# Attention with a feed-forward layer: TensorE loads the flag of the general path after the last two results

### What is the reference?

```
x = x + attention(layernorm(x), ctx)      # 8 heads of 128, softmax over 77 keys
x = x + ffn(layernorm(x))
ffn(x): shared = square(relu(x @ Ws1)) @ Ws2
        logits = x @ Wr;  top 2 of 8 experts, rw = softmax(top 2 values)
        prob   = trunc(rw on the chosen experts)     # 0 unless one weight rounds to 1
        return shared + sum over experts of prob * expert(x)
```

### What does the change do?

TensorE waits until both results of the last two tiles are written, ahead of its wait for the flag, the load and the branch.

```diff
@@ -618,6 +618,7 @@
             late_rows(LAST)
             late_rows(LAST + 1)
 
+            pe.wait_ge(y_late, 2)
             pe.wait_ge(flag_ready, 1)
             any_open = pe.value_load(flag[0:1, 0:1], min_val=0, max_val=1)
             with pe.If(any_open > 0):
```

### What does the profiler show before the change?

The page is one execution under the profiler, slowest core; times in us unless marked ns, Lnnn a source line. Parts: engine busy times, 40 slices in busy tenths (PEclk is TensorE's granted clock), DMA queues, the critical chain, the costliest instruction groups (busy, mean ns, idle before and its releaser), DMA issues.

```text
span 114.3 us, 3001 instructions
## 1 busy us (share of the span) xinstructions
PE 107.2 (94%) x827; PEld 102.6 (90%) x827; DVE 93.1 (81%) x311; ACT 80.4 (70%) x336; POOL 66.0 (58%) x106
## 2 busy tenths in 40 slices
PE   6998999999999899999999999999999999999920
PEld 6997999899998799999999999999999999999510
DVE  1039888468889899999999999999999999898630
ACT  4007926995937979797886979697887979884400
POOL 2005825956371965775677577757657882479050
PEclk9999999999999999999999999999999999999997
DMA  3999999950000020041005002200500040022340
GB/s 90 300 306 395 429 380 408 414 232 6 0 6 0 0 92 3 6 147 37 0 0 184 0 0 89 95 0 0 184 0 0 30 153 0 3 92 92 129 146 6
DMA packets 6392, 12.72 MB, mean 111 GB/s; under 512 B 624, under 2 KB 3184, under 8 KB 6256
## 3 DMA queue, kind: packets, MB, share of 16 engines
q1 hardware_dynamic: 6096, 12.36, 29.7%
q10 hardware_dynamic: 288, 0.26, 0.7%
HBM read 8.42 MB, written 2.10 MB: 92 GB/s over the span
## 4 chain that ended last, share of the span: by engine, by line
PE 77%; POOL 6%; DVE 5%; issue 4%; ACT 4%; POOLq 1%; ACTq 0%; DVEq 0%
PE s_ps L422 7%; PE s_ps L424 7%; PE s_ps L423 7%; PE o_ps L422 6%; PE o_ps L423 6%; PE o_ps L424 6%; PE g_ps L483 6%; PE f_ps L500 4%; PE f_ps L554 4%; PE o_ps L493 3%; POOL rstd L855 3%; PE s_ps L391 3%; PE s_ps L416 2%; PE g_ps L436 2%; DVE pt_lo L939 1%
## 5 line engine op out<-in xcount | busy, mean ns | idle before, releaser
L676 ACT ACTIVATE probs<-s_ps,neg_max,rstd 128x77 f32<-128x77 f32 x112 | 42.8, 439 | 7.6 <-DVE neg_max L914 7.6
L804 POOL TENSOR_TENSOR probs<-probs,recip 128x308 f32<-128x308 f32 x27 | 19.1, 706 | 21.3 <-DVE recip L920 21.2
L422 PE MATMUL o_ps<-u_hi,pt_hi 128*128 128x256 f32 (+1 forms) x80 | 23.8, 297 | 0.0
L676 ACT ACTIVATION_READ_ACCUMULATOR probs<-s_ps,neg_max,rstd 128x1 f32 x112 | 22.6, 202 | 0.0
L424 PE MATMUL o_ps<-u_lo,pt_hi 128*128 128x256 f32 (+1 forms) x80 | 22.4, 280 | 0.0
L423 PE MATMUL o_ps<-u_hi,pt_lo 128*128 128x256 f32 (+1 forms) x80 | 22.4, 280 | 0.0
L422 PE MATMUL s_ps<-a_hi,xt_hi 128*128 128x308 f32 x64 | 22.0, 344 | 0.0
L424 PE MATMUL s_ps<-a_lo,xt_hi 128*128 128x308 f32 x64 | 19.5, 304 | 0.0
L423 PE MATMUL s_ps<-a_hi,xt_lo 128*128 128x308 f32 x64 | 19.4, 303 | 0.0
L422 PEld LDWEIGHTS o_ps<-u_hi,pt_hi 128*128 128x128 f32 (+1 forms) x80 | 15.1, 188 | 0.1
L423 PEld LDWEIGHTS o_ps<-u_hi,pt_lo 128*128 128x128 f32 (+1 forms) x80 | 15.1, 189 | 0.0
(11 more groups left out here) (172 smaller groups left out, 253.5 us busy)
## 6 DMA issues: line engine op xcount, KB each, us to landing
xt_sb<-in_xt_p SPq DMA_DIRECT2D x4, 512.0 KB, 12.2
x_sb<-in_x_p SPq DMA_DIRECT2D x4, 512.0 KB, 13.0
x_sb<-x_tr SPq DMA_DIRECT2D x7, 256.0 KB, 2.4
out<-y_sb SPq DMA_DIRECT2D x6, 256.0 KB, 2.3
wqt_sb<-in_wq_p SPq DMA_DIRECT2D x4, 256.0 KB, 6.0
wo_sb<-in_wo_p SPq DMA_DIRECT2D x1, 1024.0 KB, 10.1
wk_sb<-in_wk_p SPq DMA_DIRECT2D x1, 512.0 KB, 3.8
wv_sb<-in_wv_p SPq DMA_DIRECT2D x1, 512.0 KB, 8.2
```

The source lines that it names most:

```text
L422: pe.matmul(out_ap, hi, rhs_hi, start=first, stop=False)
L676: e = act.activation(probs_of(t)[:, par, h * TK:(h + 1) * TK], s_ps[:, 2 * par + half, (h - half * H // 2) * TK:(h - half * H // 2 + 1) * TK],
L804: pool.tensor_tensor(rows, rows, recip[:, par, hs].unsqueeze(2).broadcast_to([P, H // 2, TK]), ALU.mult).then_inc(probs_ready, 1)
```

### How long did it take before?

| | before |
|---|---|
| time, median of 3 runs | 116.31 us (116.25 to 116.41) |
| profiled execution: time, span | 116.1 us, 114.3 us |
| TensorE busy | 107.2 us (94% of the span) |
| VectorE, ScalarE, GpSimd busy | 93.1, 80.4, 66.0 us |
| last matmuls (line 594) | start 108.75 us |
| last results (line 979) | start 108.62 and 109.49 us |
| SyncE's wait for the stores, ahead of line 375 | 2.7 us |
| SyncE's branch (line 375) | 113.9 us |
| closing semaphores of the engines | 114.1 to 114.2 us |

### Did it help?

Run time went down by 1.3%.

The kernel after takes 114.77 us (median of 6), the kernel before 116.28 us in the same comparison. The ratio is 0.9867, 95% interval 0.9832 to 0.9903: 1.3% faster, about 1.5 us. One execution of each kernel (116.69 us after, 118.47 us before) was in a slower state; it counts in the medians and not in the ratio.

The account below looks back on a forecast made before the run. The prediction took the kernel to be bound by the wait for its last store, not arithmetic. Landing it at about 112.1 us rather than 113.9 gave 116.31 - 1.8 = 114.5 us; it predicted 114.6 us, range 114.2 to 115.9.

Parts of the forecast that it names:

- Whose fetch it is: Tail: the fetch, about 1 us behind TensorE's branch (348 ns from 109.6 us), was taken for that branch's.
- One DMA engine held, stores behind it: Last stores: the fetch's single packet holds one DMA engine about 1.7 us; its share of the stores queues behind.
- How far things move: TensorE's tail: load, branch and fetch move back by 1.2 us, to 110.0, 110.8 and about 111.7 us.
- The sum: Whole kernel: 116.31 - 1.8 = 114.5 us, with the likeliest case put at 114.6 us.
- The term for the store: SyncE's last store: lands 1.9 to 2.3 us after its issue, at about 112.1 us rather than 113.9.
- The way to slower: Closing barrier: TensorE needs the fetched code, and the later fetch ends after today's store, for 116.7 us; chance of slower 0.06.
- the half gain: Program end: it also needs the fetch, which runs until 113.4 us; only about half a microsecond gained, 115.8 us.

### Why was the prediction right, and where its steps were off?

**The main cause.** The change is worth about 1.5 us because an instruction fetch that comes with TensorE's branch no longer runs ahead of the last stores. In the kernel before it began at 110.6 us, among them, as one packet of 0.02 MB that held one DMA engine for 10.7% x 16 x 1 us = 1.7 us; nine packets each of ScalarE's and SyncE's last stores followed only after 112.2 us, and SyncE's store landed 3.9 us after its issue. In the kernel after it began at 112.2 us, behind the last packet, and the store landed after 1.8 us. With the matmuls that the branch jumps over left out, and the branch as early as before, there was no such fetch, the store landed after 1.8 us and the kernel took 114.06 us; with the same cut and the change's wait, 114.12 us. With the fetch in place and a wait for only one of the results, the store again took 3.9 us and the kernel 115.94 us. The kernel before took 116.13 us beside these three runs.

**Whose fetch it is.** The prediction took it for that of TensorE's branch, from a lag of about 1 us. Right: it moved with that branch, from 110.6 to 112.2 us, and was gone when TensorE's matmuls behind the branch were left out.

**One DMA engine held, stores behind it.** The prediction had one DMA engine held by the fetch, with its share of the stores queued behind. Right as far as the packets' counts and times tell, but only SyncE's half was seen. The prediction read ScalarE's two stores as landed after 1.9 us; nine of ScalarE's packets in fact began between 112.2 and 113.2 us. All these stores count up one semaphore, and the landings are read from its counts, so the late part was put down to the store that was issued last. The Trainium skill, "DMA: Bandwidth & Descriptors", section on queues, rings and completion order, says that a DMA engine takes turns between queues and switches only at a packet's end. The trace agrees as far as it shows it: one packet of 0.02 MB, and what stood behind it came only after its 1.7 us, ScalarE's nine packets first and then SyncE's.

**How far things move.** The prediction had the load at 110.0, the branch at 110.8 and the fetch at 111.7 us; measured were 110.4, 111.2 and 112.2. Most of that is the last result itself, 0.35 us later in the profiled execution mostly since the first load of Wq landed later. The lag from branch to fetch held (1.0 us in both), so the fetch cleared the stores, whose packets ended before 112.0.

**The sum.** The term for the store was mis-sized: the prediction had it land 1.9 to 2.3 us after its issue, at 112.1 us, and saved 1.8 us; it landed after 1.8 us, and 3.9 - 1.8 = 2.1 us were saved there. From the last result's end to the end of the span the saving is 4.3 - 2.3 = 2.0 us, of which the later last result takes back 0.35 in the profiled execution: 1.7 us of span. In part it is luck, then, that the store landed so near the predicted 112.1 us, at 110.35 + 1.8 = 112.15: it was issued 0.35 us later and landed faster than assumed. Over the executions the medians differ by 1.51 us; 114.77 us lies beside the predicted 114.6 us, inside the range of 114.2 to 115.9.

**The way to slower, and the half gain.** The prediction allowed for 116.7 us, and for a gain of only half a microsecond. Both had the end of the program wait for the fetched code. It doesn't: before and after, TensorE reached the block's end (its drain at 110.0 and at 111.6 us) 0.6 us ahead of the fetch, and after, the closing semaphores came at 112.5 us, while the fetch, begun at 112.2, took 6.7% x 16 x 1 us = 1.07 us, to 113.3. The time outside the span did not grow either (116.1 - 114.3 = 1.8 us before, 114.44 - 112.6 = 1.8 us after). The Trainium skill, "Runtime: NRT & Kernel Launch", section on instruction fetch mechanics, says that a taken branch to code outside the fetched window must wait for a fetch before it goes on, and that code comes in blocks of 16 KiB. The size fits the 0.02 MB; the wait does not show here, so presumably the target was there already and the fetch brought what lay beyond it. That is inferred, and no run tells apart whether the jump sets the fetch off or a block boundary that it crosses.

**Left open.** The run with TensorE's matmuls left out was 0.7 us below the changed kernel in the medians (114.06 and 114.77 us). The two were timed in different comparisons, and the intervals of their ratios to the kernel before overlap (0.9784 to 0.9867, and 0.9832 to 0.9903), so it is not shown that they differ. Their tails behind the last result agree within 0.1 us (2.2 and 2.3 us); in the profiled executions the difference lies ahead of the last result, which ends at 109.96 and at 110.32 us. The start of the kernel, which is the same in all of them, does vary: in the five traces VectorE's first sum, which waits for the first load of Wq, starts between 7.68 and 8.25 us. That this makes the difference of the medians was not tested.

### What carries over to other kernels?

At the end of a kernel, look for instruction fetches among the last stores: a stretch of the DMA view in which no packet begins, and behind it a few that trickle on, is the sign. If an engine that has nothing more to do branches over a long piece of code, let it do so late enough that the fetch comes behind the last stores' packets; here a branch that began as the last result ended (both at 109.8 us) gave no gain, and one that began 0.9 us behind it (111.2 and 110.3 us) gave the 1.5 us. Read the landing of each of several stores on one semaphore with care, and check it by the queues' packets.

### What did the runs show of the hardware?

- The fetch's lag behind the branch was 1.0 us before and after (109.6 to 110.6, 111.2 to 112.2), but 1.8 us with the wait for one result (109.8 to 111.6), where nine more of ScalarE's packets ran ahead of it (none stood behind it).
- The fetch took 1.7 us where it began among the stores' packets, 5.5% x 16 x 1 us = 0.88 us with the wait for one result, where no other packet began beside it, and 1.07 us alone behind the stores.
- Half as many packets behind the fetch hardly moved the end, as the fetch itself came later. Before, the fetch ended at about 112.3 us with eighteen packets behind it, the last at about 113.4; with the wait for one result it ended at about 112.5 us with nine behind it, the last at about 113.3. Both stores landed after 3.9 us.
- TensorE's branch took 348 ns over the general path and 210 ns with the path's matmuls left out.
